# A gated cross-attention block with a quantized feed-forward: VectorE's small blocks split into single steps, repeated waits dropped, two warm-up products fewer, new engine orders

## The chip, the cores and the metric

The kernel runs on one core of a Trainium2 chip, in one launch. Five engines run their own instruction queues in order and meet only at semaphores: TensorE (PE, matrix products into PSUM), VectorE (DVE), ScalarE (ACT), GpSimd (POOL) and SyncE (SP, which here issues most DMAs). The metric is the device time in microseconds (us). A profile is of one execution; its span is the time from the first to the last instruction of the engines, and some 1.8 us of the device time lie around it.

## What is computed

Four batches of 256 rows of x (256 wide), each with a context of 512 rows. Cut to what matters:

```python
scores = layernorm(x) @ ctx.T / sqrt(256);  scores = where(mask, scores, -1e30)
x = x + tanh(g_xattn) * where(any(mask), softmax(scores) @ ctx, 0)
x = x + tanh(g_ffn) * bitlinear(gelu(bitlinear(layernorm(x), w1)), w2)
# bitlinear: activations quantized per row, 127 / max|row|, to int8;
# weights to -1, 0, 1 with the scale 1 / mean|w|; w1 is 1024x256, w2 256x1024
```

## The kernel before

**Tiles.** The 1024 rows are 8 tiles of 128 rows, t = 0 to 7; a batch b holds tiles 2b and 2b+1. Almost every step exists once for each tile or batch and is a small function (`mask_and_max(t)`, `scores_a(t)`, ...). Each engine's order is a flat list of calls, written out by hand at the end of its block; the engine takes them strictly in that order, and each call begins with waits on the semaphores of what it reads and of buffers that must be free.

**Attention, for each batch.** VectorE takes mean and variance of x (`ln1_stats`, L606), GpSimd centres it (`centre1`; VectorE for batch 0) and forms the reciprocal deviation (`ln1_rstd`). TensorE transposes x and the context into PSUM (`transpose_xs`, L851; `transpose_ctx`, L863; `transpose_first_ctx`, L870, for the two halves of batch 0). fp32 precision comes from splitting: ScalarE copies a tile out of PSUM rounded (`split_..._hi`), VectorE subtracts it from PSUM (`split_..._lo`), and TensorE multiplies three times: `scores_a` hi x hi, `scores_b` lo x hi, `scores_c` hi x lo, two products of 128x512 each. VectorE adds the mask and takes the row minimum of the negated scores (`mask_and_max`, L619), ScalarE exponentiates and sums (`exp`, L483), TensorE transposes (`transpose_E`), the result is split again (`split_ET_hi`, `split_ET_lo`) and read out in three groups of four products (`readout_a`, `_b`, `_c`). `readout_scales(b)` (L656) is a block of four small VectorE operations: the gate of the batch, the reciprocal of the softmax sums, and the product of both for each tile. `add_readout(t)` (L669) gives x1. The mask is made by ScalarE, `mask_to_bias(b)` (L461).

**Feed-forward, for each batch.** VectorE: `ln2_stats(b)` (L675); GpSimd: `centre2(t)` (L330), `ln2_rstd(b)`; VectorE: `row_absmax(b)` (L684), then `quant1_scales(b)` (L689), again a small block: the reciprocal of the maximum, two scales qscale1 (each reads that reciprocal), and the reciprocal of these. GpSimd quantizes (`quant1(t)`, L342) and forms the descale (`hidden_descale(b)`, L348). TensorE transposes q1, ScalarE copies it (`copy_q1T`), TensorE multiplies (`hidden(t)`, four products of 128x512), ScalarE applies the gelu (`gelu(t)`, L519), VectorE finds the maximum of 1025 columns of h (`hidden_absmax(t)`, L722) and its reciprocal (`quant2_scales(t)`, L728), GpSimd quantizes (`quant2(t)`, L367; for the last tile VectorE, `quant2_last`, L732). TensorE transposes (`transpose_q2`, L959), ScalarE copies (`copy_q2T`), TensorE multiplies (`ffn_out(t)`, L970, eight products of 128x256), VectorE adds (`add_ffn(t)`, L739), and SP stores each tile.

**Weights.** ScalarE sums absolute values (`weight_abs`, L494), TensorE sums over partitions (`sum_weight_abs`), VectorE forms the means (`weight_mean`, L701). ScalarE quantizes w1 (`quant_w1`, L501), GpSimd w2 (`quant_w2`); SP moves each half with a transposing DMA (`move_w1`, L267; `move_w2`, L272), and VectorE (`copy_w1T`, L716) and ScalarE (`copy_w2T`, L507) unpack.

**Warm-up.** TensorE begins with ten products of zeros, 128x512 bf16 (`WARM`, L61; L842 to L846), and puts six more between the first transpositions (`keep_warm`, L848). They use no input.

**Buffers.** PSUM has 8 banks; the tables from L243 on say which step of which tile uses which bank. Where two uses of a bank meet, a wait in TensorE's list (such as `pe.wait_ge(max_ok, 3)`) keeps the second behind the reader of the first. E, ET, h and q2 have four buffers each.

**Loads.** ScalarE's queue issues the two halves of context 0 and the gates; SP issues, in order, x(0), x(1), c(1), the mask, x(2), c(2), w1, w2, x(3), c(3). Then SP waits for the quantized weights, and at last for the results.

Of the kernel before, what the change touches and what calls it, by code (L numbers as in the profile page):

```python
# [48 lines left out]
def gated_block(nc, x, ctx_in, mask, g_xattn, g_ffn, w1, w2, out):  # L49
# [11 lines left out]
    WARM = 10  # L61

    with ExitStack() as stack:
# [101 lines left out]
        h_guard_ok = sem("h_guard_ok")  # L165
# [78 lines left out]
        KEEP_BANK = (1, 2, 1, 1, 1, 1)  # L244
        GATE_BANK = 3
        XS_BANK = (3, 5, 6, 1)
        CTX_BANK = ((0, 2), (4, 0), (7, 5), (4, 3))
        SCORE_BANK = (2, 1, 1, 3, 2, 0, 3, 4)
        PROB_BANK = (2, 4, 6, 7, 0, 7, 5, 1)
        READOUT_BANK = (0, 7, 5, 1, 1, 3, 7, 4)  # L250
        Q1_BANK = (5, 6, 3, 3)
        W_SUM_BANK = (5, 4)
        HIDDEN_BANKS = (6, 2, 0, 6, 3, 0, 3, 5)
        Q2_BANK = (2, 6, 0, 2, 1, 5, 6, 5)
        FFN_BANK = (2, 0, 7, 2, 1, 0, 6, 0)

        @block.sync
        def _(sp):
# [33 lines left out]
            move_w2(0)  # L292
            move_w1(1)
            move_w2(1)
# [11 lines left out]
        def _(pool):  # L306
# [96 lines left out]
            centre2(4)
            ln2_rstd(2)
            centre2(5)
            quant2(0)
            descale_ffn(0)
# [10 lines left out]
            hidden_descale(3)  # L418
            quant2(3)
            quant2(4)  # L420
            descale_ffn(1)
            quant2(5)
            descale_ffn(2)
            quant2(6)
# [7 lines left out]
        def _(act):  # L432
# [121 lines left out]
            exp(1)
            split_ET_hi(0)
            split_xsT_hi(2)
            split_cT_hi(2, 1)
            split_ET_hi(1)
            weight_abs(0)
            weight_abs(1)  # L560
            exp(2)
            quant_w1(0)
            exp(3)
            split_ET_hi(2)
            split_xsT_hi(3)
            split_cT_hi(3, 0)
            split_ET_hi(3)
            split_cT_hi(3, 1)
            split_c_hi(2)
            quant_w1(1)  # L570
            exp(4)
            copy_w2T(0)
            exp(5)
            mask_to_bias(3)
            split_ET_hi(4)
            split_c_hi(3)
            split_ET_hi(5)
            copy_w2T(1)
# [3 lines left out]
            gelu(0)  # L582
            split_ET_hi(6)
            split_ET_hi(7)
            copy_q1T(1)
            gelu(1)
            copy_q2T(0)
            gelu(2)
            copy_q1T(2)
            gelu(3)  # L590
# [14 lines left out]
        def _(dve):  # L605
# [542 lines left out]
```

## Time and profile before

| | us |
|---|---|
| median of three runs | 65.64 |
| lowest and highest of them | 64.07, 66.01 |
| profiled execution | 64.31 |
| its span | 62.5 |

| engine | busy us | share of the span | instructions |
|---|---|---|---|
| TensorE, products | 56.1 | 90% | 382 |
| TensorE, weight loads | 43.0 | 69% | 382 |
| VectorE | 51.6 | 83% | 152 |
| ScalarE | 50.4 | 81% | 79 |
| GpSimd | 43.1 | 69% | 74 |

TensorE's products overlap in the record, so that a busy share of 90% doesn't say that no product more would fit. Of the chain of work that ended last, VectorE holds 51%, TensorE 26%, GpSimd 9%, and 9% is "issue": time in which an engine waited for nothing that the profile shows. The granted TensorE clock, which the profile gives as a share of full speed, is 1.00 in every stretch of the page.

### The profile page before, as it was taken

To read this page: it belongs to the slowest core of one execution; us is meant where nothing else is said; L and a number is where in the kernel's file an instruction comes from. 1 tells how busy PE (TensorE), PEld (TensorE's weight loads), DVE (VectorE), ACT (ScalarE), POOL (GpSimd) and SP (SyncE) were. 2 spreads that over 40 slices of the span, in tenths; PEclk is the share of its full clock that TensorE was granted. 3 is DMA by queue.
4 is the path that set the end of the run, shared out by engine and by line. 5 is a ranking of instruction groups with operands and counts; after the bars stand their busy time and mean duration, and the time that the engine had idled before them with its cause. 6 is when DMAs were issued, how large, how long until landed. Compare 5 with 4: busy or idle time off the path is not lost.

```text
span 62.5 us, 1266 instructions
## 1 busy us (share of the span) xinstructions
PE 56.1 (90%) x382; PEld 43.0 (69%) x382; DVE 51.6 (83%) x152; ACT 50.4 (81%) x79; POOL 43.1 (69%) x74
## 2 busy tenths in 40 slices
PE   2999999999999999999999999999995299989920
PEld 0336866898989988897889856894641158769810
DVE  3129696649999999999999999999989999999530
ACT  0442999979999999999997997935988999999200
POOL 4000787892039749889888999898989998898000
PEclk9999999999999999999999999999999999999999
DMA  0799999999800008405800000000000002003742
GB/s 0 244 329 412 232 415 371 373 398 402 342 5 10 0 5 158 94 0 112 145 0 0 10 0 0 0 0 0 5 0 0 0 0 84 0 10 93 248 168 84
DMA packets 7115, 7.42 MB, mean 119 GB/s; under 512 B 3524, under 2 KB 5572, under 8 KB 7108
## 3 DMA queue, kind: packets, MB, share of 16 engines
q1 hardware_dynamic: 6816, 6.82, 33.7%
q10 hardware_dynamic: 292, 0.52, 2.5%
q8 instruction: 3, 0.05, 0.4%
q14 instruction: 4, 0.03, 0.2%
HBM read 5.51 MB, written 1.05 MB: 105 GB/s over the span
## 4 chain that ended last, share of the span: by engine, by line
DVE 51%; PE 26%; issue 9%; POOL 9%; DVEq 0%; POOLq 0%
DVE absmax L725 10%; PE psum L846 7%; DVE E L626 6%; DVE cT_lo L648 6%; DVE ET_lo L653 6%; PE psum L974 6%; POOL q L371 4%; DVE x L672 3%; DVE stats L679 3%; DVE absmax L686 3%; PE psum L859 2%; PE psum L849 2%; DVE qscale L696 2%; PE psum L889 2%; DVE readout_scale L666 2%
## 5 line engine op out<-in xcount | busy, mean ns | idle before, releaser
L725 DVE TENSOR_REDUCE absmax<-h 128x1 f32<-128x1025 f32 x8 | 9.7, 1214 | 0.0
L327 POOL TENSOR_TENSOR c_lo<-c_sb,c_hi 128x1024 fp32r<-128x1024 f32 x4 | 9.6, 2388 | 0.0
L532 ACT ACTIVATE q2T<-psum 128x1024 bf16<-128x1024 int8 x8 | 7.8, 1039 | 1.8 <-PE psum L966 1.7
L322 POOL TENSOR_SCALAR xs<-x_sb,mv 128x256 f32<-128x256 f32 x6 | 2.8, 480 | 9.2 <-DVE mv L612 9.2
L525 ACT ACTIVATE h<-psum,descale 128x1024 f32<-128x1024 f32 x8 | 8.8, 1120 | 0.4 <-POOL q L371 0.2
L371 POOL TENSOR_SCALAR q<-h,qscale 128x1024 int8<-128x1024 f32 x7 | 7.8, 1114 | 0.4
L974 PE MATMUL psum<-w2T,q2T 128*128 128x256 bf16 x64 | 8.0, 273 | 0.0
L955 PE MATMUL psum<-w1T,q1T 128*128 128x512 bf16 x32 | 7.7, 380 | 0.1
L626 DVE CUSTOM_DVE_ANT_0 E<-psum,mask_bias,rstd 128x512 f32<-128x512 f32 x8 | 6.0, 744 | 1.8 <-PE psum L903 1.3
L974 PEld LDWEIGHTS psum<-w2T,q2T 128*128 128x128 bf16 x64 | 6.0, 98 | 0.8
L485 ACT ACTIVATE E<-E,neg_max 128x512 f32<-128x512 f32 x8 | 5.9, 738 | 0.4 <-DVE neg_max L626 0.4
L889 PE MATMUL psum<-cT_hi,xsT_hi 128*128 128x512 f32 x16 | 5.7, 438 | 0.1
L931 PE MATMUL psum<-c_hi,ET_lo 128*128 128x256 f32 x32 | 5.3, 287 | 0.2 <-DVE ET_lo L653 0.2
L653 DVE TENSOR_TENSOR ET_lo<-psum,ET_hi 128x512 fp32r<-128x512 f32 x8 | 5.4, 681 | 0.0
L846 PE MATMUL psum<-warm 128*128 128x512 bf16 x10 | 4.2, 610 | 1.2 <-DVE warm L745 1.2
L896 PE MATMUL psum<-cT_hi,xsT_lo 128*128 128x512 f32 x16 | 5.3, 412 | 0.0
L903 PE MATMUL psum<-cT_lo,xsT_hi 128*128 128x512 f32 x16 | 5.3, 410 | 0.0
L919 PE MATMUL psum<-c_hi,ET_hi 128*128 128x256 f32 x32 | 5.2, 285 | 0.0
L492 ACT ACTIVATE ET_hi<-psum 128x512 fp32r<-128x512 f32 x8 | 4.9, 615 | 0.3 <-PE psum L910 0.3
L609 DVE BATCH_NORM_STATS2 stats<-x_sb 128x6 f32<-128x256 f32 x8 | 3.0, 415 | 2.5 <-DMA x_sb<-in_x_dram 2.5
L925 PE MATMUL psum<-c_lo,ET_hi 128*128 128x256 f32 x32 | 5.0, 278 | 0.0
L955 PEld LDWEIGHTS psum<-w1T,q1T 128*128 128x128 bf16 x32 | 2.8, 98 | 3.1 <-DVE x L672 0.3
(85 smaller groups left out, 144.3 us busy)
## 6 DMA issues: line engine op xcount, KB each, us to landing
w_sb<-in_L_ffn_w_dram SPq DMA_DIRECT2D x2, 1024.0 KB, 10.8
c_sb<-in_ctx_dram SPq DMA_DIRECT2D x3, 512.0 KB, 7.3
x_sb<-in_x_dram SPq DMA_DIRECT2D x4, 256.0 KB, 5.3
out_dram<-x1c SPq DMA_DIRECT2D x8, 128.0 KB, 1.8
c_sb<-in_ctx_dram ACTq DMA_DIRECT2D x2, 256.0 KB, 4.1
mask_sb<-in_mask_BxS_bk_dram SPq DMA_DIRECT2D x1, 256.0 KB, 6.2
w1m<-w1q SPq DMA_TRANSPOSE x2, 3.5
w2m<-w2q SPq DMA_TRANSPOSE x2, 2.7
```

The costliest lines, as they stand in the source:

```text
L327: pool.tensor_tensor(c_lo[:, b % 2, :, :], c_sb[:, b, :, :], c_hi[:, b % 2, :, :].bitcast(F32), ALU.subtract).then_inc(c_lo_ok, 1)
L371: pool.tensor_scalar(q2[:, t % HBUF, :], h[:, t % HBUF, 0:H], qscale2[:, t:t + 1], QMAX, ALU.mult, ALU.mult).then_inc(q2_ok, 1)
L485: act.activation(E[:, t % EBUF, :], E[:, t % EBUF, :], ACT.Exp, bias=neg_max[:, t:t + 1], scale=-1.0, accum_out=row_sum[:, t:t + 1]).then_ ...
L525: act.activation(h[:, t % HBUF, 0:H], psum[:, n:n + 2, :].rearrange("p a n -> p (a n)"), ACT.Gelu, scale=descale1[:, t:t + 1]).then_inc(ge ...
L532: act.activation(q2T[:, t % HBUF, :].rearrange("p (g i r) -> p g i r", i=2, r=P), pairs(psum[:, Q2_BANK[t], 0:H // 4]), ACT.Copy).then_inc ...
L626: dve.tensor_tensor_reduce(out=E[:, t % EBUF, :], in0=psum[:, SCORE_BANK[t], :], in1=mask_bias[:, t // RT, :], scale=rstd1[:, t:t + 1], sc ...
L653: dve.tensor_tensor(ET_lo[:, t % EBUF, :], psum[:, PROB_BANK[t], :], ET_hi[:, t % EBUF, :].bitcast(F32), ALU.subtract).then_inc(ET_lo_ok, 1)
L725: dve.tensor_reduce(absmax2[:, t:t + 1], h[:, t % HBUF, :], AX.X, ALU.max, apply_absolute_value=True).then_inc(absmax2_ok, 1)
L846: pe.matmul(psum[:, WARM_BANK, :], warm[:, 0:P], warm[:, :], start=True, stop=True)
L889: pe.matmul(psum[:, SCORE_BANK[t], :], xsT_hi[:, b % 2, k, rows], cT_hi[:, b % 2, k, :], start=(k == 0), stop=False)
L955: last = pe.matmul(psum[:, HIDDEN_BANKS[t] + n, :], q1T[:, k, t, :], w1T[:, k, n * BANK:(n + 1) * BANK], start=(k == 0), stop=(k == KD - 1))
L974: last = pe.matmul(psum[:, FFN_BANK[t], 0:D], q2T[:, t % HBUF, j * P:(j + 1) * P], w2T[:, j, :], start=(j == 0), stop=(j == HT - 1))
```

## The change

It has five parts, all in the engines' programs; the operations and their shapes stay the same, but for two warm-up products.

1. `WARM` goes from 10 to 8.
2. Two blocks of VectorE are split, so that other work can be placed between their steps. `readout_scales(b)` becomes `batch_gate(b)`, `invert_sums(b)` and `readout_scales(b)`; `quant1_scales(b)` becomes `invert_absmax1(b)`, `quant1_scales(b)` and `invert_qscale1(b)`.
3. Waits that an earlier wait of the same engine has already met are dropped (an event of the batch for its second tile, a constant that was ready at the first use).
4. The PSUM bank tables are new, and with them the waits in TensorE's list.
5. The lists of all four engines are laid out anew, and on SP `move_w2(1)` goes ahead of `move_w1(1)`.

```diff
-    WARM = 10
+    WARM = 8
@@ SP
             move_w1(0)
             move_w2(0)
+            move_w2(1)
             move_w1(1)
-            move_w2(1)
@@ VectorE
-            def readout_scales(b):
-                dve.wait_ge(gates_ok, 1)
+            def batch_gate(b):
+                if b == 0:
+                    dve.wait_ge(gates_ok, 1)
                 dve.wait_ge(mask_ok, b + 1)
                 dve.tensor_scalar(gate[:, b:b + 1], masked[:, b:b + 1], (M - 0.5) * MASKED, tanh_g[:, 0:1],
                                   ALU.is_lt, ALU.mult).then_inc(gate_row_ok, 1)
+
+            def invert_sums(b):
                 dve.wait_ge(exp_ok, RT * (b + 1))
                 dve.reciprocal(inv_sum[:, RT * b:RT * b + RT], row_sum[:, RT * b:RT * b + RT]).then_inc(inv_sum_ok, 1)
+
+            def readout_scales(b):
                 dve.wait_ge(gate_row_ok, b + 1)
                 dve.wait_ge(inv_sum_ok, b + 1)
...
+            def invert_absmax1(b):
+                dve.wait_ge(absmax1_ok, b + 1)
+                dve.reciprocal(inv_absmax1[:, RT * b:RT * b + RT], absmax1[:, RT * b:RT * b + RT])\
+                    .then_inc(inv_absmax1_ok, 1)
+
             def quant1_scales(b):
-                t = slice(RT * b, RT * b + RT)
-                dve.wait_ge(absmax1_ok, b + 1)
-                dve.reciprocal(inv_absmax1[:, t], absmax1[:, t]).then_inc(inv_absmax1_ok, 1)
                 dve.wait_ge(rstd2_ok, b + 1)
                 dve.wait_ge(inv_absmax1_ok, b + 1)
...
+            def invert_qscale1(b):
                 dve.wait_ge(qscale1_ok, RT * (b + 1))
-                dve.reciprocal(inv_qscale1[:, t], qscale1[:, t]).then_inc(inv_qscale1_ok, 1)
@@ one of the dropped waits
             def mask_and_max(t):
                 dve.wait_ge(scores_mm, t + 1)
-                dve.wait_ge(mask_ok, t // RT + 1)
-                dve.wait_ge(rstd1_ok, t // RT + 1)
+                if t % RT == 0:
+                    dve.wait_ge(mask_ok, t // RT + 1)
+                    dve.wait_ge(rstd1_ok, t // RT + 1)
```

The new lists, as far as the parts below speak of them (one line for each engine and stretch):

```text
ScalarE, front: split_first_cT_hi(0), split_c_hi(0), split_first_cT_hi(1), split_xsT_hi(0), split_c_hi(1),
  split_cT_hi(1,0), split_xsT_hi(1), split_cT_hi(1,1), tanh_gates, mask_to_bias(0), (1), (2), exp(0),
  split_cT_hi(2,0), exp(1), split_ET_hi(0), split_cT_hi(2,1), weight_abs(0), split_ET_hi(1), mask_to_bias(3), exp(2),
  split_xsT_hi(2), weight_abs(1), split_ET_hi(2), exp(3), quant_w1(0), ...
ScalarE, middle: exp(4), exp(5), quant_w1(1), split_c_hi(3), split_ET_hi(4), copy_w2T(0), split_ET_hi(5), exp(6),
  copy_q1T(0), exp(7), load_gelu, split_ET_hi(6), split_ET_hi(7), copy_q1T(1), gelu(0), gelu(1), copy_w2T(1), ...
VectorE, front: split_first_cT_lo(0), split_xsT_lo(0), split_first_cT_lo(1), ln1_stats(2), split_cT_lo(1,0), (1,1),
  mask_and_max(0), split_xsT_lo(1), mask_and_max(1), split_cT_lo(2,0), copy_gates, invert_sums(0), split_ET_lo(0),
  split_cT_lo(2,1), batch_gate(0), (1), ln1_stats(3), readout_scales(0), mask_and_max(2), (3), ...
VectorE, late: row_absmax(2), add_readout(6), invert_absmax1(2), quant1_scales(2), hidden_absmax(0), invert_qscale1(2),
  quant2_scales(0), add_readout(7), ln2_stats(3), hidden_absmax(1), row_absmax(3), quant2_scales(1), invert_absmax1(3),
  quant1_scales(3), hidden_absmax(2), quant2_scales(2), hidden_absmax(3), invert_qscale1(3), quant2_scales(3),
  hidden_absmax(4), (5), quant2_scales(4), add_ffn(0), quant2_scales(5), ..., quant2_last, add_ffn(1) to (7)
GpSimd, late: quant1(4), (5), hidden_descale(2), quant2(0), centre2(6), (7), ln2_rstd(3), quant2(1), ...
TensorE, front: ..., transpose_ctx(1,0), keep_warm(4), (5), transpose_xs(1), transpose_ctx(1,1), scores_a(0), ...
```

## Rows read from the trace of the kernel before

**Rows 1.** By stretch: length, busy PE, PEld, DVE, ACT, POOL; clock, DMA share, GB/s.

```profile
8.69:28.72 20.03, 20.03 (x135) 17.59 (x134) 17.88 (x56) 19.68 (x38) 13.98 (x19) 1.00 0.54 183
28.98:47.23 18.25, 17.92 (x118) 13.30 (x118) 17.40 (x60) 15.64 (x25) 16.41 (x29) 1.00 0.12 22
47.23:59.85 12.62, 10.48 (x95) 7.76 (x94) 11.25 (x20) 10.71 (x12) 9.84 (x17) 1.00 0.19 63
```

**Rows 2.** Timeline of TensorE, front: start us, us, line, operation xcount [idle before].

```profile
1.18 4.24 PE L846 MATMUL psum<-warm 128*128 128x512 bf16 x10 [1.18 <-DVE warm L745]
5.25 0.60 PE L874 MATMUL psum<-ident,c_sb 128*128 128x128 f32 x4
...
11.29 0.60 PE L866 MATMUL psum<-ident,c_sb 128*128 128x128 f32 x4
...
28.98 0.73 PE L889 MATMUL psum<-cT_hi,xsT_hi 128*128 128x512 f32 x2
```

**Rows 3.** Timeline of TensorE, late: a wait for q, the last three products.

```profile
49.89 0.38 PE L966 MATMUL psum<-ident,q 128*128 128x128 f16 x4 [0.86 <-POOL q L371]
...
57.07 2.78 PE L974 MATMUL psum<-w2T,q2T 128*128 128x256 bf16 x24
```

**Rows 4.** Timeline of VectorE, up to 15.18 us.

```profile
7.95 0.69 DVE L643 TENSOR_TENSOR cT_lo<-psum,cT_hi 128x512 fp32r<-128x512 f32 x1 [0.74 <-ACT cT_hi L444]
...
9.15 0.74 DVE L609 BATCH_NORM_STATS2 stats<-x_sb 128x6 f32<-128x256 f32 x2
9.81 0.30 DVE L612 BATCH_NORM_AGGREGATE mv<-stats 128x2 f32<-128x6 f32 x2
10.64 0.75 DVE L626 CUSTOM_DVE_ANT_0 E<-psum,mask_bias,rstd 128x512 f32<-128x512 f32 x1 [0.53 <-ACT mask_bias L464]
...
13.30 0.75 DVE L626 CUSTOM_DVE_ANT_0 E<-psum,mask_bias,rstd 128x512 f32<-128x512 f32 x1 [1.30 <-PE psum L903]
...
13.98 1.28 DVE L648 TENSOR_TENSOR cT_lo<-psum,cT_hi 128x512 fp32r<-128x512 f32 x2
15.18 0.15 DVE L638 COPY tanh_g<-psum 128x2 f32<-128x2 f32 x1
```

**Rows 5.** Timeline of VectorE, small blocks near 37 us.

```profile
36.31 0.15 DVE L692 RECIPROCAL inv_absmax<-absmax 128x2 f32<-128x2 f32 x1
36.56 0.33 DVE L696 TENSOR_SCALAR qscale<-rstd,inv_absmax 128x1 f32<-128x1 f32 x2
36.93 0.17 DVE L699 RECIPROCAL inv_qscale<-qscale 128x2 f32<-128x2 f32 x1
...
37.53 0.15 DVE L662 RECIPROCAL inv_sum<-row_sum 128x2 f32<-128x2 f32 x1
37.79 0.34 DVE L666 TENSOR_SCALAR readout_scale<-inv_sum,gate 128x1 f32<-128x1 f32 x2
```

**Rows 6.** Timeline of ScalarE.

```profile
9.79 0.61 ACT L464 ACTIVATE mask_bias<-mask_sb 128x512 bf16<-128x512 uint8 x1
...
16.85 1.95 ACT L497 ACTIVATE h<-w_sb 128x2048 f32<-128x2048 f32 x1
```

**Rows 7.** DMA issues, KB each, us from issue (0.72, 1.17, 5.52) to landing.

```profile
c_sb<-in_ctx_dram ACTq DMA_DIRECT2D x1, 256.0 KB, 3.7
...
c_sb<-in_ctx_dram ACTq DMA_DIRECT2D x1, 256.0 KB, 4.5
...
x_sb<-in_x_dram SPq DMA_DIRECT2D x1, 256.0 KB, 11.1
```

**Rows 8.** Timeline of GpSimd: centre2(6) and centre2(7), then the rstd.

```profile
44.51 0.94 POOL L332 TENSOR_SCALAR x1c<-x,mv 128x256 f32<-128x256 f32 x2
...
45.81 0.70 POOL L340 TENSOR_TENSOR rstd<-var,power 128x2 f32<-128x2 f32 x1
```

**Rows 9.** Timeline of VectorE, absmax of h of tile 2, last add.

```profile
47.01 1.22 DVE L725 TENSOR_REDUCE absmax<-h 128x1 f32<-128x1025 f32 x1
...
59.89 0.48 DVE L742 SCALAR_TENSOR_TENSOR x1c<-psum,descale,x 128x256 f32<-128x256 f32 x1 [0.39 <-PE psum L974]
```

More of the change, by code:

```diff
@@ L243, in gated_block @@
         WARM_BANK = 0
[L244 to L255, printed above, removed]
+        KEEP_BANK = (1, 2, 1, 1, 1, 5)
+        GATE_BANK = 5
+        XS_BANK = (3, 1, 3, 5)
+        CTX_BANK = ((0, 2), (4, 5), (4, 2), (2, 7))
+        SCORE_BANK = (0, 2, 6, 4, 1, 3, 6, 2)
+        PROB_BANK = (1, 0, 0, 4, 7, 0, 0, 2)
+        READOUT_BANK = (5, 6, 0, 1, 1, 4, 4, 5)
+        Q1_BANK = (6, 7, 4, 3)
+        W_SUM_BANK = (4, 6)
+        HIDDEN_BANKS = (5, 1, 0, 5, 3, 1, 2, 4)
+        Q2_BANK = (0, 5, 1, 1, 0, 4, 5, 4)
+        FFN_BANK = (0, 6, 7, 1, 0, 2, 1, 4)
         @block.sync
@@ L401, in _ @@
             quant1(3)
+            centre2(4)
+            centre2(5)
+            ln2_rstd(2)
             hidden_descale(1)
[L403 to L407, printed above, removed]
             quant1(4)
@@ L410, in _ @@
             hidden_descale(2)
+            quant2(0)
             centre2(6)
@@ L418, in _ @@
             hidden_descale(3)
+            descale_ffn(0)
             quant2(3)
             quant2(4)
+            quant2(5)
+            quant2(6)
             descale_ffn(1)
-            quant2(5)
             descale_ffn(2)
-            quant2(6)
             descale_ffn(3)
@@ L555, in _ @@
             split_ET_hi(0)
+            split_cT_hi(2, 1)
+            weight_abs(0)
+            split_ET_hi(1)
+            mask_to_bias(3)
+            exp(2)
             split_xsT_hi(2)
-            split_cT_hi(2, 1)
-            split_ET_hi(1)
-            weight_abs(0)
             weight_abs(1)
-            exp(2)
+            split_ET_hi(2)
+            exp(3)
             quant_w1(0)
-            exp(3)
-            split_ET_hi(2)
             split_xsT_hi(3)
+            split_c_hi(2)
+            split_ET_hi(3)
             split_cT_hi(3, 0)
-            split_ET_hi(3)
             split_cT_hi(3, 1)
-            split_c_hi(2)
+            exp(4)
+            exp(5)
             quant_w1(1)
-            exp(4)
+            split_c_hi(3)
+            split_ET_hi(4)
             copy_w2T(0)
[L573 to L576, printed above, removed]
             split_ET_hi(5)
-            copy_w2T(1)
             exp(6)
@@ L581, in _ @@
             exp(7)
-            gelu(0)
+            load_gelu()
             split_ET_hi(6)
@@ L804, in _ @@
             ln2_stats(2)
-            hidden_absmax(0)
             split_ET_lo(6)
-            quant2_scales(0)
             split_ET_lo(7)
+            invert_qscale1(1)
             row_absmax(2)
             add_readout(6)
+            invert_absmax1(2)
             quant1_scales(2)
+            hidden_absmax(0)
+            invert_qscale1(2)
+            quant2_scales(0)
             add_readout(7)
@@ L820, in _ @@
             hidden_absmax(3)
+            invert_qscale1(3)
             quant2_scales(3)
             hidden_absmax(4)
+            hidden_absmax(5)
             quant2_scales(4)
             add_ffn(0)
-            hidden_absmax(5)
             quant2_scales(5)
@@ L830, in _ @@
             quant2_scales(7)
+            quant2_last()
             add_ffn(1)
-            quant2_last()
             add_ffn(2)
```

257 lines of the change are left out of this document (143 added, 114 removed).

## The prediction, made before the changed kernel was timed

> **What bounds the kernel now.** I read the busy time by stretch first, then the timelines of VectorE, TensorE, ScalarE and GpSimd one by one, and last the DMA landings. Two engines share the bound. In the stretch from the first scores to 28.72 us TensorE is busy 20.03 of 20.03 us; from 28.98 to 47.23 it is busy 17.92 of 18.25, and to 59.85 10.48 of 12.62 [rows 1]. These busy times count overlapping matmuls: in slots (start to start) its timeline has twelve holes after 28.72, together 4.45 us, from the 0.26 ahead of 28.98 [rows 2] to a last one of 0.38 at 55.7; more than half lies after 47.2, the longest ends at 49.89, where 0.86 is a wait for q of tile 2 [rows 3]. VectorE idles in plain sight only before 13.30 us: 0.74, 0.53 and 1.30 [rows 4]. From 13.30 to 56.5 it always has something next, but not back to back: after a result that its next instruction needs there is a hole. So: TensorE's order is tight until about 29 us, VectorE's order sets the pace after it, and the last 2.6 us are three output products [rows 3].
>
> **Slots.** An instruction of VectorE that waits for nothing starts 0.08 before the recorded end of the one in front: two subtractions of 128x512 take 1.20, so 0.60 a slot [rows 4]. The small block shows the exceptions [rows 5]. The reciprocal ends at 36.46, qscale starts at 36.56: against 36.38 that is a hole of 0.18. The second qscale ends at 36.89, the reciprocal of it starts at 36.93: 0.12. inv_sum ends at 37.68, its readers start at 37.79: 0.19.
>
> **1. The split of the small blocks.** Before, each of the 4 batches pays 0.18 + 0.12 + 0.19 = 0.49. After, inv_sum is apart from its readers in all four batches (4 x 0.19 = 0.76), the reciprocal of qscale in all four (4 x 0.12 = 0.48), but the reciprocal of absmax only in batches 0 and 1 (2 x 0.18 = 0.36); in batches 2 and 3 it still stands right ahead of quant1_scales. Sum 1.60. Two reciprocals for the second quantization also move behind another instruction, about 0.1 each; one of them and the last qscale (0.12) lie behind the checkpoint I use below, so up to there the split is worth 1.60 - 0.12 + 0.10 = 1.58. The instructions stay; only holes go. Bounds: 0, where VectorE would wait for another engine at that place anyway, and 1.8.
>
> The Trainium skill, "VectorE: DVE Perf Modes", section "The DRAIN you can't avoid", says that a semaphore between chained operations costs nothing extra. Its sum would be a split that brings 0, and 64.0 us in all. The trace disagrees for these one-column instructions, by the holes just read.
>
> **2. The repeated waits.** They were met long before (an event of the batch's first tile, a weight that was ready). I cost them at 0: the sequencer runs ahead while the engine works, and mask_and_max with three waits follows without a hole where the data are there. The upper bound for one is the shortest hole read above, 0.12 [rows 5], and it would only count where the engine is dry; they are ready waits of a queue that is full, so I take 0.
>
> **3. The front.** Before, VectorE has finished the first two mask_and_max, both xsT_lo and the four cT_lo of batches 0 and 1 at 15.18 [rows 4]. After: ScalarE copies xsT_hi(0) in 7.4 to 8.0, the tanh no longer ahead of it. VectorE: xsT_lo(0) 8.0 to 8.6, cT_lo 9.2, the statistics of batch 2 (0.66 and 0.22 for the aggregates [rows 4]) 10.1, cT_lo(1,0) 10.7, cT_lo(1,1) 11.3, which needs ScalarE's copy at 10.4. The masks now come after c_hi(1), two cT_hi, xsT_hi(1) and tanh: mask 0 is ready at 11.0; now it is begun at 9.79 and ready at 10.5 [rows 6]. That would cost VectorE 0.5, but two subtractions lie in the place; without that cover the wait of 0.53 [rows 4] would be 1.0. Then mask_and_max(0) 11.3 to 12.0, xsT_lo(1) 12.6, mask_and_max(1) at 12.75 (TensorE has score 1 by then) to 13.45. All that 15.18 stood for is done at 13.5: a lead of 1.68. Its bounds: 2.57, all three idle times gone, and 0.4, if the masks hold it as they hold it now.
>
> **4. Two warm-up products fewer.** The ten take 4.07 from 1.18 to 5.25 [rows 2]: 0.427 each. Eight end at 4.6, and the first half of context 0 has landed at 0.72 + 3.7 = 4.4 [rows 7]. So its transposition begins 0.65 earlier, at first at the slow rate. The second half, issued at 1.17, lands at 5.7 [rows 7], so its transposition starts near 5.75 against 6.12. Of 0.85 removed, some 0.4 is left. TensorE then does ctx(1,1) ahead of score 0, which begins at 8.8 as before (8.69): its 0.35 [rows 2] is lead. With this TensorE reaches 28.98 about 0.8 to 0.9 ahead.
>
> **5. New orders: what VectorE waits for instead.** I followed the new orders of the four engines with these slots. New waits on VectorE up to the first hidden absmax behind the last quant1_scales: 0.5 near 14 us (inv_sum and ET_lo of tile 0 need exp(1) and ET_hi(0), which ScalarE reaches at 14.3 and 14.8); 0.3 near 16.3, because x of batch 3, issued at 5.52, lands only at 16.6 [rows 7], or near 22.5 for exp(3), one taking the place of the other; 0.35 and 0.3 near 43.5 and 44.6. The last two are GpSimd's: quant2(0), 1.1, now stands ahead of centre2(6), centre2(7) and the rstd, a chain of 2.0 (44.51 to 46.51) [rows 8]. Sum 1.5. ScalarE has weight_abs(0), 1.95 [rows 6], ahead of ET_hi(1): readout 1 can't start before 17.7, and TensorE has score 3 and readout 0 to do until 18.8, which cover it. load_gelu moves the table load ahead of two ET_hi that now wait for it; VectorE has two adds, scales and statistics to do there. SP: w2's second transposing DMA goes ahead of w1's second, which waits for quant_w1(1) at 28.8 and lands near 32.5; VectorE wants it at 34.2. Slack 1.7, cost 0.
>
> **Sum.** At hidden_absmax(2), before at 47.01 [rows 9]: 1.68 from the front, 1.58 from the holes, less 1.5 of new waits: lead 1.8, so 45.2. From there the tail is six absmax of 1.22 with their reciprocals and holes, then q2, then TensorE's products: 12.88 from 47.01 to the last add at 59.89 [rows 9]. The new order saves 0.1 on one reciprocal; quant2_last before add_ffn(1) gains nothing, since TensorE is busy with other products. Lead at the end 1.9. TensorE must give this too: 0.85 at 28.98, then 1.05 of its 4.45 of idle slots, so it isn't the limit. Profiled execution 64.31 (span 62.5, 1.8 around it): 64.31 - 1.9 = 62.4, span 60.6. The median of the runs shown, 65.64, is 1.3 above this execution, and the runs spread from 64.07 to 66.01; the forecast is in terms of the profiled one, and the upper part of the range holds that spread.
>
> **Rivals.**
> *The lead is lost on the way (64.0; within 2%).* Two scarce engines, an order fixed by hand: if the new waits are 3.1 and not 1.5, the holes have only changed their name. For it: TensorE has no idle before 28.72 [rows 1], and 1.5 of waits come from a reckoning whose slots err by some 0.05 each. Against: the lead of 1.7 at 13.5 hangs on idle times that are plain to see.
> *The clock (64.3 to 66.3; slower).* TensorE runs at its low level, 0.427 for 512 columns, during nine products and rises about 3.9 after the first [rows 2]. Eight products and transpositions may leave it low for longer. The front from 4.6 to score 0 holds six groups of transpositions of 0.44 and six products of 0.22, 3.96: at 1.2 GHz twice that, so at worst 4 us, 62.4 + 4 = 66.4, less what VectorE's waits hide. It decides from about 9 us on: each us more at the low level costs half of it, and the lead of 1.9 is gone when the rise comes 3.8 late. Against: TensorE stays busy without a pause, and the granted clock is 1.00 in each stretch after it [rows 1].
> The Trainium skill, "TensorE: Matmul & The Clock Gate", Part 4, says that transpositions don't count as TensorE activity in the way that products do; by it the low level would last past 5.1 us, which speaks against this change. In this trace products alone stood ahead of the rise, so its rows don't settle it.
> *More than forecast (61.2).* No new waits but those of GpSimd: 1.68 + 1.58 - 0.65 + 0.1 = 2.7, and 0.4 if the 0.4 of the warm-ups carries through.
>
> **How the numbers follow.** Forecast 0.55 (61.7 to 63.2), more than forecast 0.12, lead lost 0.22, clock 0.11, of which half ends slower. 2%, 1.3 us, is about what a measurement of this kernel can tell from no change; so faster means below 63.0. Forecast and more hold nearly all of it: 0.66. Same 0.25, slower 0.09. The range from 61.2 to 64.9 leaves out about 0.05 below and 0.1 above.
>
> **What would show it.** VectorE's cT_lo(2,0) at 13.5, where the tanh_g copy now begins at 15.18; no hole of 0.19 ahead of readout_scale; the absmax of h of tile 2 near 45.2; first context transposition at 4.6 and products of 0.22 behind it; q of tile 2 on TensorE near 48 instead of 49.89. Wrong, if VectorE shows waits of over 0.5 for ScalarE or TensorE between 14 and 44 us, or if the keep-warm products take 0.43.

## The result and the profile after

The changed kernel takes 63.91 us in the median of ten runs (63.64 to 65.07), the kernel before 65.12 of ten (64.07 to 66.06). Over comparable executions the ratio is 0.9934 [0.9908, 0.9959]; the medians lie further apart only because half of the runs of before (65.6 to 66.1) fell into a longer form of the same execution, which the ratio leaves out. So the change brings 0.4 us (0.0066 x 64.35), where 1.9 were forecast; that is under 2%, though the interval excludes 1. The profiled execution agrees: span 61.9 instead of 62.5.

Busy time by stretch, columns as in [rows 1]:

```profile
8.69:28.72 20.03, 20.03 (x138) 17.80 (x136) 18.49 (x61) 19.55 (x42) 14.88 (x19) 1.00 0.56 189
28.98:47.23 18.25, 17.49 (x120) 13.15 (x119) 17.52 (x55) 16.23 (x23) 15.27 (x28) 1.00 0.09 18
47.23:59.30 12.07, 10.46 (x97) 7.62 (x94) 10.76 (x22) 10.30 (x12) 9.75 (x18) 1.00 0.16 56
```

TensorE is still busy throughout the first stretch. In the chain that ended last VectorE fell from 51% to 27%; GpSimd (11%) and DMA (10%) hold a share of it now.

TensorE's front, as [rows 2]:

```profile
1.17 3.59 PE L878 MATMUL psum<-warm 128*128 128x512 bf16 x8 [1.17 <-DVE warm L761]
4.56 1.06 PE L906 MATMUL psum<-ident,c_sb 128*128 128x128 f32 x4
5.42 0.71 PE L881 MATMUL psum<-warm 128*128 128x512 bf16 x2
...
7.84 0.66 PE L898 MATMUL psum<-ident,c_sb 128*128 128x128 f32 x4 [0.40 <-DMA c_sb<-in_ctx_dram]
...
9.55 0.70 PE L922 MATMUL psum<-cT_hi,xsT_hi 128*128 128x512 f32 x2
```

The eight warm-up products end in time for the first half of context 0 at 4.56, as forecast (4.6). Its four transpositions then take 0.86 a group, against 0.44 for the same group at 6.62 (next start 7.05): TensorE is still at its low rate and leaves it between 5.4 and 6.0 (its two keep-warm products take 0.54 to the next start, where one alone takes 0.22 at 6.40). Then c(1), which SP issued at 1.64, lands only 6.1 later, and `transpose_ctx(1,0)` waits 0.40 for it. Score 0 begins at 9.55, where 8.8 was forecast.

VectorE's timeline, first at the places of [rows 4] and [rows 5], then up to [rows 9]:

```profile
13.55 0.75 DVE L630 CUSTOM_DVE_ANT_0 E<-psum,mask_bias,rstd 128x512 f32<-128x512 f32 x1 [0.51 <-PE psum L938]
...
14.24 0.69 DVE L652 TENSOR_TENSOR cT_lo<-psum,cT_hi 128x512 fp32r<-128x512 f32 x1
...
15.19 0.17 DVE L669 RECIPROCAL inv_sum<-row_sum 128x2 f32<-128x2 f32 x1 [0.19 <-ACT E L487]
15.68 0.69 DVE L657 TENSOR_TENSOR ET_lo<-psum,ET_hi 128x512 fp32r<-128x512 f32 x1 [0.32 <-ACT ET_hi L494]
...
34.97 0.15 DVE L701 RECIPROCAL inv_absmax<-absmax 128x2 f32<-128x2 f32 x1
35.05 1.11 DVE L733 TENSOR_SCALAR w1T<-w1m 128x1024 bf16<-128x1024 int16 x1
36.08 0.32 DVE L708 TENSOR_SCALAR qscale<-rstd,inv_absmax 128x1 f32<-128x1 f32 x2
36.32 0.15 DVE L669 RECIPROCAL inv_sum<-row_sum 128x2 f32<-128x2 f32 x1
...
37.17 0.32 DVE L675 TENSOR_SCALAR readout_scale<-inv_sum,gate 128x1 f32<-128x1 f32 x2
...
45.21 0.69 DVE L696 TENSOR_REDUCE absmax<-x1c 128x2 f32<-128x512 f32 x1 [0.43 <-POOL x1c L332]
...
46.28 0.34 DVE L708 TENSOR_SCALAR qscale<-rstd,inv_absmax 128x1 f32<-128x1 f32 x2 [0.18 <-POOL rstd L340]
46.53 1.21 DVE L741 TENSOR_REDUCE absmax<-h 128x1 f32<-128x1025 f32 x1
...
59.26 0.48 DVE L758 SCALAR_TENSOR_TENSOR x1c<-psum,descale,x 128x256 f32<-128x256 f32 x1 [0.39 <-PE psum L1014]
```

What stood at 15.18 in [rows 4] is done at 14.24, a lead of 0.94, not 1.68. Waits for ScalarE follow, 0.19 and 0.32. Near 35 us the holes are gone: other work stands between the reciprocal of absmax (34.97) and qscale (36.08), and between inv_sum (36.32) and its readers (37.17). But one filler, the copy of w1T, takes 1.11 us. At 45.21 and 46.28 GpSimd is waited for, 0.43 and 0.18. The absmax of h of tile 2 starts at 46.53, 0.48 ahead of [rows 9] (forecast 1.8), the last add 0.63 ahead.

GpSimd's timeline: the subtraction beside the copy, and the chain that VectorE waits for (compare [rows 8]):

```profile
33.47 2.41 POOL L327 TENSOR_TENSOR c_lo<-c_sb,c_hi 128x1024 fp32r<-128x1024 f32 x1
...
42.41 0.65 POOL L353 TENSOR_SCALAR descale<-inv_qscale,rstd,k 128x1 f32<-128x1 f32 x2 [0.37 <-DVE inv_qscale L713]
43.03 1.11 POOL L373 TENSOR_SCALAR q<-h,qscale 128x1024 int8<-128x1024 f32 x1
...
45.54 0.70 POOL L340 TENSOR_TENSOR rstd<-var,power 128x2 f32<-128x2 f32 x1
```

And the copy in the kernel before, timelines of VectorE and of GpSimd:

```profile
33.69 0.44 DVE L718 TENSOR_SCALAR w1T<-w1m 128x1024 bf16<-128x1024 int16 x1
```

```profile
33.67 1.19 POOL L332 TENSOR_SCALAR x1c<-x,mv 128x256 f32<-128x256 f32 x2
34.83 2.38 POOL L327 TENSOR_TENSOR c_lo<-c_sb,c_hi 128x1024 fp32r<-128x1024 f32 x1
```

Before, the copy ran beside `centre2(2)` and (3), took 0.44, and the two centrings took 1.19, not the 0.94 of [rows 8]. After, it meets the subtraction c_lo(3): this runs from 33.47 to 35.88, and the copy, begun at 35.05, ends at 36.16, which is 0.28 after it. That is a wait for GpSimd that no semaphore makes and no column of waits shows: it is inside the 1.11 that VectorE counts as busy. The description of the chip at the head of this document says that the engines meet only at semaphores; these rows show a second place where two of them meet.

### The profile page after: what moved, and what is told of

Same layout as the page of the kernel before. It is cut to its first block, busy times and chain, and to the rows that moved or that the text cites. A ratio compares the mean times of both kernels' runs of the same rounds, so it can differ in the third digit from the quotient of the medians.

```text
span 61.9 us, 1217 instructions
## 1 busy us (share of the span) xinstructions
PE 55.4 (89%) x380; PEld 42.6 (69%) x380; DVE 51.6 (83%) x152; ACT 50.7 (82%) x80; POOL 42.8 (69%) x74
## 2 busy tenths in 40 slices
DMA packets 7114, 7.42 MB, mean 120 GB/s; under 512 B 3524, under 2 KB 5572, under 8 KB 7108
## 3 DMA queue, kind: packets, MB, share of 16 engines
HBM read 5.51 MB, written 1.05 MB: 106 GB/s over the span
## 4 chain that ended last, share of the span: by engine, by line
DVE 27%; PE 25%; ACT 13%; POOL 11%; DMA 10%; issue 8%; SPq 1%; DVEq 0%
DMA c_sb<-in_ctx_dram 10%; PE psum L1014 10%; ACT h L499 6%; POOL q L373 5%; DVE E L630 5%; DVE ET_lo L657 4%; DVE absmax L696 3%; PE psum L994 3%; DVE x L682 3%; PE psum L1005 3%; ACT E L487 3%; PE psum L898 2%; ACT ET_hi L494 2%; DVE stats L689 2%; PE psum L938 2%
## 5 line engine op out<-in xcount | busy, mean ns | idle before, releaser
L332 POOL TENSOR_SCALAR x1c<-x,mv 128x256 f32<-128x256 f32 x8 | 3.8, 479 | 1.7 <-DVE mv L692 1.5
L945 PE MATMUL psum<-ident,E 128*128 128x128 f32 x32 | 4.7, 274 | 0.0
```

## Experiments

Each run is given as its median, the number of runs, and the ratio to the kernel before with its 95% interval. Where nothing else is said the edit is made on the kernel after. A profile is of one execution, and the fronts of these executions differ: with the same front program, mask_and_max(1) starts between 12.90 (h1_clo) and 13.65 (e3_invq). So positions late in two profiles are compared only with their fronts beside them.

### A port that two engines share

**e4_w1T: the copy behind `add_readout(4)`.**

```diff
-            copy_w1T(1)
             quant1_scales(1)
             invert_sums(3)
             add_readout(4)
+            copy_w1T(1)
```

> The changed kernel with copy_w1T(1) moved behind add_readout(4), out of the time in which GpSimd runs its 2.4 us subtraction (33.47 to 35.88). Theory B: the copy took 1.11 us instead of 0.43 because GpSimd held the memory port that a fast VectorE copy shares; here it takes 0.43 and hidden(0) still starts near 36.6. Time: up to 0.5 us faster if VectorE is the bound at 36 us, 0 if GpSimd is. Rival: the copy waits for its DMA (w1, second half, issued at 29.79); then it is 0.43 wherever it is late enough, but the record at the old place would show a wait and not a long operation.

Measured: 63.15 us (6), 0.9805 [0.9757, 0.9852], 0.76 faster than after, more than the 0.5 expected. Its VectorE and GpSimd:

```profile
35.73 0.41 DVE L733 TENSOR_SCALAR w1T<-w1m 128x1024 bf16<-128x1024 int16 x1
```

```profile
33.33 2.40 POOL L327 TENSOR_TENSOR c_lo<-c_sb,c_hi 128x1024 fp32r<-128x1024 f32 x1
35.83 1.12 POOL L344 TENSOR_SCALAR q<-x1c,qscale 128x256 int8<-128x256 f32 x2
```

The copy begins as the subtraction ends (35.73) and takes 0.41. In the profile the absmax of h of tile 2 stands at 45.83, 0.70 ahead of after. Of this 0.22 is the front (mask_and_max(2) at 18.02 instead of 18.24). The other 0.48 is the 0.70 that the copy is shorter, less a hole of 0.18 that is open again, because the copy no longer stands between the reciprocal of absmax (34.76) and qscale (35.02). What GpSimd does beside it now, quant1, takes 1.12 for two instead of 0.94: the delay goes both ways, but here a short copy costs GpSimd 0.2 where a long subtraction costs VectorE 0.7.

**h1_clo: take the other party away.** The copy stays where it was, c_lo(3) goes behind quant1(3).

```diff
             ln2_rstd(1)
-            split_c_lo(3)
             quant1(2)
             quant1(3)
+            split_c_lo(3)
```

> The changed kernel with GpSimd's subtraction of batch 3 (split_c_lo(3)) behind quant1(3) instead of ahead of quant1(2), and copy_w1T(1) where the change has it. Theory B: the copy at 35 us now meets no subtraction and takes 0.42 us instead of 1.11 to 1.18, at the same place in VectorE's list. The time is no test here: the subtraction ends some 2 us later, and TensorE's readout_b(6) will wait for it, so no gain or a loss up to 1 us. Rival (the copy is long because of its place, its input just landed): 1.1 again.

Measured: 64.34 us (12), 1.0014 [0.9992, 1.0036]. VectorE and GpSimd:

```profile
34.64 0.41 DVE L733 TENSOR_SCALAR w1T<-w1m 128x1024 bf16<-128x1024 int16 x1
```

```profile
35.28 0.94 POOL L344 TENSOR_SCALAR q<-x1c,qscale 128x256 int8<-128x256 f32 x2 [2.12 <-DVE qscale L708]
36.18 2.38 POOL L327 TENSOR_TENSOR c_lo<-c_sb,c_hi 128x1024 fp32r<-128x1024 f32 x1
```

At the same place in VectorE's list the copy takes 0.41 with nothing beside it. The kernel is even some 0.5 slower than after for it, because GpSimd now idles for 2.12 ahead of quant1(2) and does the 2.38 of the subtraction later. So the collision is shown by either party; only moving the copy pays.

Up to 33 us this kernel has the orders of after, and its execution had a better front, which shows how far a lead is carried:

```profile
12.90 0.75 DVE L630 CUSTOM_DVE_ANT_0 E<-psum,mask_bias,rstd 128x512 f32<-128x512 f32 x1 [0.33 <-PE psum L938]
...
15.03 0.69 DVE L657 TENSOR_TENSOR ET_lo<-psum,ET_hi 128x512 fp32r<-128x512 f32 x1 [0.32 <-ACT ET_hi L494]
...
16.71 0.75 DVE L612 BATCH_NORM_STATS2 stats<-x_sb 128x6 f32<-128x256 f32 x2
```

c(1) landed 0.6 sooner than in after (5.5 after its issue) and TensorE was fast from 4.9 on, so mask_and_max(1) starts at 12.90, 0.65 ahead of after. The whole 0.65 is still there at ET_lo(0) (15.03 against 15.68). Then VectorE meets the landing of x(3) (issued at 5.71, 11.0 later, so 16.71): the statistics start only 0.41 ahead (after: 17.12), and 0.41 is what reaches mask_and_max(2) (17.83) and the copy (34.64).

**e6_w1T0: a second collision.** `copy_w1T(0)` is moved forward, behind `split_cT_lo(3,0)`, beside c_lo(2).

> The changed kernel with copy_w1T(0) moved into GpSimd's 2.4 us subtraction of batch 2 (behind split_cT_lo(3, 0), near 28.3 us), a second collision beside the one of copy_w1T(1). Theory B: the copy takes from 28.4 to the end of the subtraction at 29.5, so 1.0 us or more instead of 0.42, and the kernel is 0.5 to 0.7 us slower. Rival (the long second copy had another cause): 0.42 and no difference.

Measured: 64.93 us (12), 1.0082 [1.0050, 1.0113], 1.0 slower than after (expected 0.5 to 0.7).

```profile
28.17 1.47 DVE L733 TENSOR_SCALAR w1T<-w1m 128x1024 bf16<-128x1024 int16 x1
```

```profile
26.94 2.41 POOL L327 TENSOR_TENSOR c_lo<-c_sb,c_hi 128x1024 fp32r<-128x1024 f32 x1
```

The copy takes 1.47 and ends at 29.64, the subtraction at 29.35: again 0.29 after it. In the profile the kernel loses 0.9: the copy's excess of 1.05 and a new wait of 0.35 for TensorE at 32.84, less 0.34, because the other copy now meets only the end of its subtraction and takes 0.77 instead of 1.11, and with 0.14 of a better front.

The same holds wherever a trace of these runs has a copy that begins inside a subtraction, seven times in six kernels: it takes between 0.77 and 1.47, by where it begins, and ends 0.28 or 0.29 after the subtraction.

The Trainium skill, "SBUF — State Buffer", section "SBUF: two separate sides", says that VectorE, in its fast modes for two ports, and GpSimd share a pair of ports as an exclusive lock: whoever starts first holds it for the whole instruction, the other is blocked fully. For a copy that begins inside a subtraction the traces agree (0.28 or 0.29 after its end; 0.41 in h1_clo without it). The other way they show GpSimd's pairs longer by 0.18 (e4_w1T) and 0.25 (before), less than the 0.41 and 0.44 of the copies; so a block for the copy's whole length isn't shown there.

### What the holes are worth

**e2_whole: the small blocks whole again in the new order.** Each block stands where `readout_scales` or `quant1_scales` stood, all else is as after. For quant1_scales(1) and readout_scales(3):

```diff
-            invert_absmax1(1)
             copy_w1T(1)
+            invert_absmax1(1)
             quant1_scales(1)
-            invert_sums(3)
+            invert_qscale1(1)
             add_readout(4)
             add_readout(5)
+            batch_gate(3)
+            invert_sums(3)
             readout_scales(3)
```

> The changed kernel with the two kinds of small VectorE blocks whole again (gate, reciprocal of the sums and scales together; reciprocal of absmax, qscale and its reciprocal together), each at the place of its main step; all else as changed. Theory A: ScalarE (14 to 33 us) and GpSimd (42 to 49 us) set the pace, so the 1.6 us of holes in VectorE are mostly slack: 0 to 0.5 us slower. Rival, the prediction's term: the holes are worth 1.6 us and the new order gave them back; then 1.2 to 1.6 us slower, above 65.1.

Measured: 65.35 us (6), 1.0146 [1.0096, 1.0196], 1.44 slower than after; absmax of h of tile 2 at 47.89 (after 46.53). Both profiles have mask_and_max(2) at nearly the same time (18.27 and 18.24), so the 1.36 at the absmax is lost behind it. The prediction's term for the split, 1.58, is nearly met, but the edit changes more than the holes: it holds that of e3_invq below, which gives 0.3 back, and the copy meets less of the subtraction (0.82 instead of 1.11). So 1.4 is a lower estimate of what the split is worth in this order. The run does not part the holes themselves from the steps' new places.

**h3_whole_w1T: whole blocks, and the copy moved as in e4_w1T.**

> The changed orders with the small blocks whole, and copy_w1T(1) behind add_readout(4). With e2 and e4 it makes a square of split and collision. Theory: the copy took 0.82 there, so 0.4 us faster than the kernel with whole blocks (65.35), 64.9, and still above the kernel before (64.3): the new orders alone are no gain, and the split is worth 1.4 us or more in them. Rival: the new orders lost only by the collision; then at or under 64.3.

Measured: 65.02 us (5), 1.0129 [1.0098, 1.0159]; the copies take 0.56 and 0.43. So the new orders without the split are slower than the kernel before, collision or not, and with the copy moved the split is worth 65.02 - 63.15 = 1.9 (2.1 by the two ratios; the same reserve holds for the edit).

**s1_split_only: the kernel before with its blocks split, the steps spread over neighbouring instructions.**

```diff
+            batch_gate(1)
             ln2_stats(0)
+            invert_sums(1)
+            split_ET_lo(2)
             readout_scales(1)
-            split_ET_lo(2)
             mask_and_max(4)
```

(and so for the other batches and for quant1_scales)

> The kernel before with nothing but the two small blocks of VectorE split and their steps one operation apart: inv_sum away from its readers in all batches, the reciprocal of qscale behind the next operation in all, the reciprocal of absmax away from qscale in batches 0 to 2. Holes removed: 4 x 0.19 + 4 x 0.12 + 0.18 + 2 x 0.08 = 1.4 us. Theory C (after the run with the blocks whole): VectorE is the bound and a hole in it is worth about its length in either order, so 1.1 to 1.4 us faster than the kernel before. Rival: the holes count only in the new order, because in the old one VectorE then waits for TensorE, which has no idle before 28.72; then under 0.5 us.

Measured: 64.62 us (12), 1.0008 [0.9967, 1.0049]: nothing. VectorE's timeline:

```profile
41.88 0.69 DVE L690 TENSOR_REDUCE absmax<-x1c 128x2 f32<-128x512 f32 x1 [0.49 <-POOL x1c L332]
...
47.21 0.33 DVE L702 TENSOR_SCALAR qscale<-rstd,inv_absmax 128x1 f32<-128x1 f32 x2 [0.18 <-POOL rstd L340]
47.47 1.21 DVE L734 TENSOR_REDUCE absmax<-h 128x1 f32<-128x1025 f32 x1
```

The time of the holes comes back as waits for GpSimd: 0.49 and 0.18 here, and 0.42 at 35.64 for x1c of the batch before. The absmax of h of tile 2 stands at 47.47, behind even [rows 9], but this execution had the later front, mask_and_max(1) at 13.89 against 13.30 in [rows 4]. Counted from there it is 33.58 against 33.71 us, so 0.13 of the 1.4 is left. (Later rows of this execution aren't used: the clock fell, see the last section.)

**s2_split_pool: the same, with GpSimd's part of the new order.** On GpSimd both centrings go ahead of ln2_rstd, for batches 1 and 2, and hidden_descale(1) behind them.

> The kernel before with the split alone, and in GpSimd's list the order of the changed kernel for batches 1 and 2: both centre2 of a batch ahead of its ln2_rstd (1.1 us), and hidden_descale(1) behind them. Theory E: the split alone brought nothing because VectorE, its holes gone, then waited for GpSimd's centre2 (0.42 and 0.49 us in its profile); with this the waits are gone and the split pays: 0.6 to 1.0 us faster than the kernel before. Rival: the split is hidden by TensorE, then no difference, and the waits turn up at a wait for a product.

Measured: 64.31 us (12), 0.9946 [0.9908, 0.9985]: 0.35 gained, expected were 0.6 to 1.0.

```profile
43.02 1.20 DVE L734 TENSOR_REDUCE absmax<-h 128x1 f32<-128x1025 f32 x1
...
45.37 0.69 DVE L690 TENSOR_REDUCE absmax<-x1c 128x2 f32<-128x512 f32 x1 [0.95 <-POOL x1c L332]
...
46.69 1.21 DVE L734 TENSOR_REDUCE absmax<-h 128x1 f32<-128x1025 f32 x1
```

VectorE reaches the absmax of h of tile 1 at 43.02 (before 44.27), 1.25 ahead, and then waits 0.95 for x1c, to start the absmax of h of tile 2 at 46.69. The split works as costed until about 43 us; from there GpSimd's chain decides. So a hole has no price of its own: 0 in the old order, 1.4 or more in the new one, and 0.35 for split and GpSimd order together (GpSimd's order alone was not run).

### The front

**e1_warm10 and e5_b_warm8: `WARM` alone, in either kernel.** The first is after with 10 products, the second before with 8.

> The changed kernel with ten warm-up products again. Theory A (from the trace after): the front waits for context 1, which lands at 7.79 us, so the warm-ups are not on the path: first context transposition near 5.2 instead of 4.56, context 1 at 7.8 as before, time within 0.1 us of the changed kernel. Rival: eight warm-ups brought the 0.4 us that the prediction gave them; then 0.4 us slower, 64.3. Second rival: eight leave the clock low for longer, then ten are faster.

> The kernel before with eight warm-up products and nothing else. Theory D: the front is then held by the landing of context 1 (6.9 to 7.8 us) and of the mask (8.3), so 0 to 0.3 us faster. Rival 1 (the prediction's term): 0.4 us faster. Rival 2: the clock rises later with eight, slower by up to 1 us; then the keep-warm products take 0.43 each in the profile.

Measured: e1_warm10 64.45 us (12), 0.9981 [0.9933, 1.0030]; by the ratios 0.3 slower than after, but the two intervals overlap. e5_b_warm8 64.58 (12), 0.9989 [0.9953, 1.0026], nothing. In the old order TensorE's context transposition starts at 4.56 with eight, but c(1) landed 5.9 after its issue, its transposition starts at 7.57 (before 7.42), and mask_and_max(1) at 13.29 (before 13.30). With ten in the new order mask_and_max(1) starts at 13.97, 0.42 behind after, and the last add is 0.47 behind. TensorE's front in this run:

```profile
1.17 4.45 PE L878 MATMUL psum<-warm 128*128 128x512 bf16 x10 [1.17 <-DVE warm L761]
5.41 1.04 PE L906 MATMUL psum<-ident,c_sb 128*128 128x128 f32 x4
6.26 0.62 PE L881 MATMUL psum<-warm 128*128 128x512 bf16 x2
```

The first four transpositions take 0.85 behind ten products too, and the rate rises only near 6.3. With eight, e2_whole has 0.46 for the same group:

```profile
4.67 0.63 PE L906 MATMUL psum<-ident,c_sb 128*128 128x128 f32 x4
5.13 0.59 PE L881 MATMUL psum<-warm 128*128 128x512 bf16 x2
```

The two extremes also have eight. In e6_w1T0 the rate rises during the last warm-up product (the next start is 4.43), in e3_invq the second group of transpositions still takes 0.85 (next start 7.12):

```profile
1.18 3.31 PE L878 MATMUL psum<-warm 128*128 128x512 bf16 x8 [1.18 <-DVE warm L761]
```

```profile
6.27 1.01 PE L906 MATMUL psum<-ident,c_sb 128*128 128x128 f32 x4
```

So the rise came between 4.2 and 7.1 with eight and between 5.0 (before) and 6.5 (s1_split_only) with ten. In these executions the number of products doesn't order it, and one profile says little about it.

**f1_front and f2_front_x3: a longer lead at 13 us.** f1_front is e4_w1T with score 1 ahead of `transpose_ctx(2,0)` and the gates on TensorE; f2_front_x3 also loads x(3) ahead of w1.

```diff
             scores_c(0)
+            scores_b(1)
+            scores_c(1)
             pe.wait_ge(cT_lo_ok, 3)
             transpose_ctx(2, 0)
-            scores_b(1)
             pe.wait_ge(cT_lo_ok, 4)
             broadcast_gates()
-            scores_c(1)
@@ f2_front_x3 alone
             load_c(2)
+            load_x(3)
...
-            load_x(3)
             load_c(3)
```

> The changed kernel with copy_w1T(1) at its better place, and in TensorE's front the transposition (2, 0) and the broadcast of the gates (together 0.7 us) behind score 1 instead of ahead of it. Theory F: a lead in the front cannot pass ln1_stats(3), whose x lands at 16.6 to 16.9 us, by more than 0.2 us: mask_and_max(1) 0.4 to 0.6 us earlier, mask_and_max(2) 0.1 to 0.2 earlier, time 0 to 0.2 us under the kernel with the moved copy (63.15). Rival, the prediction's step 3: the lead is carried, 0.4 to 0.6 us faster.

> As f1, and x of batch 3 is loaded ahead of w1 and w2. Theory F: the floor of 16.7 us is gone, ln1_stats(3) waits for nothing, mask_and_max(2) 0.4 to 0.5 us earlier than in the kernel with the moved copy, 62.7. Rival: ScalarE (weight_abs(0) for 1.9 us ahead of ET_hi(1)) is the next floor and there is no gain over f1; or w1 now lands later than weight_abs(0) wants it and all is slower.

Measured: f1_front 63.22 us (6), 0.9811 [0.9761, 0.9861], as e4_w1T; f2_front_x3 62.95 (6), 0.9769 [0.9705, 0.9834].

```profile
12.88 0.74 DVE L630 CUSTOM_DVE_ANT_0 E<-psum,mask_bias,rstd 128x512 f32<-128x512 f32 x1
...
15.30 0.69 DVE L657 TENSOR_TENSOR ET_lo<-psum,ET_hi 128x512 fp32r<-128x512 f32 x1 [0.60 <-ACT ET_hi L494]
```

mask_and_max(1) starts at 12.88 (e4_w1T 13.33), but ET_lo(0) only at 15.30 (15.46): of 0.45 ahead, 0.16 is left, the rest is a wait of 0.60 for ET_hi(0). ScalarE has exp(1) earlier, at 13.70 instead of 14.12, but the transposition of E of tile 0 starts at 14.03 on TensorE in both kernels, and ET_hi(0) waits for it. The statistics then start at 16.76, where x(3) has just landed (issued at 5.88, 10.9 later), so its landing is the next limit. My number for f1_front (no gain) held; its reason, x(3) late, was only half of it.

In f2_front_x3 x(3) lands before 12. The statistics start at 16.42, earlier than x(3) lands where w1 and w2 are loaded ahead of it (16.6 to 16.9), and mask_and_max(2) at 17.53 (f1_front 17.89). The lead itself is partly of this execution: TensorE's low rate ended sooner, and `transpose_ctx(1,0)` starts at 7.41 instead of 7.73. The 0.27 less in the time lies within the overlap of the intervals.

### The waits, GpSimd's chain, and the sum

**e7_waits: all repeated waits put back.**

> The changed kernel with all the repeated waits put back. Theory: 0, within 0.15 us, since they are met when the queue reaches them and the sequencers run ahead. Rival: each costs up to 0.05 us where its engine is tight; of the 40 on VectorE and TensorE that would be up to 1 us slower.

Measured: 63.80 us (6), 0.9897 [0.9853, 0.9941], the last add at 59.26 as in after, with a front 0.14 ahead and a copy 0.07 longer. They cost nothing that these runs could tell.

**e3_invq: `invert_qscale1(2)` right behind `quant1_scales(2)`, ahead of the absmax of 1.2.**

```diff
             quant1_scales(2)
-            hidden_absmax(0)
             invert_qscale1(2)
+            hidden_absmax(0)
```

> The changed kernel with one step moved: the reciprocal of qscale of batch 2 right behind quant1_scales(2), ahead of the 1.2 us absmax of h. Theory A: GpSimd waits 0.37 us at 42.4 for exactly this reciprocal, and its queue from there to quant2(2) at 49.5 is without a hole that matters and releases TensorE; so 0.3 us faster, 63.6, with the hole of 0.12 us back in VectorE. Rival (VectorE is the bound there): 0 to 0.1 us slower.

Measured: 63.58 us (6), 0.9859 [0.9806, 0.9912], 0.3 faster than after, as expected. This opens a hole of 0.12 on VectorE again and ends the 0.37 for which GpSimd's descale waits at 42.41; descale and quant2(0) now follow quant1 without a pause (42.22, 42.90). With quant1 0.19 later than in after (41.30 against 41.11), x1c is still ready sooner, and VectorE takes it at 45.10 with no wait, where after waits 0.43 until 45.21. The last add stands at 59.16, 0.10 ahead of after, though the front was 0.10 behind.

**g1_both: e3_invq and e4_w1T together.**

> The changed kernel with both single moves: copy_w1T(1) behind add_readout(4), and the reciprocal of qscale of batch 2 right behind quant1_scales(2). They act at different places (35 us on VectorE, 42 us on GpSimd), so the gains should add: 0.75 and 0.3, 62.8. Rival: the first only brings VectorE to a wait for GpSimd, then no more than the first alone, 63.15.

Measured: 63.58 us (6, from 62.8 to 64.6), 0.9804 [0.9720, 0.9888]. The last add stands at 58.30 (e4_w1T 58.58), so the profile adds 0.28; the times scatter too much to say so, and the ratio is that of e4_w1T.

**h2_all: f2_front_x3 and e3_invq together.**

> All moves that helped in one kernel: copy_w1T(1) behind add_readout(4), the reciprocal of qscale of batch 2 early, score 1 ahead of the transposition (2, 0) and the gates, x of batch 3 ahead of w1. Theory: 62.6, 0.3 under the kernel without the reciprocal's move (62.95), which is the gain that this move showed alone. Rival: the moves act on one chain and don't add, 62.95.

Measured: 62.52 us (6), 0.9754 [0.9713, 0.9794], the last add at 57.80. It is the fastest version, 1.4 below after with no operation changed: the copy moved, one reciprocal moved back, score 1 and x(3) forward.

## Why the prediction was right or wrong

The time lay in the range, but the range (61.2 to 64.9) holds the time of before too, so that says little. The gain was forecast as 1.9 and is 0.4. Compared at the absmax of h of tile 2, where 1.8 were forecast and 0.48 are there:

- **Step 1, the holes: right.** 1.58 forecast, 1.4 or more by e2_whole. What it didn't say is the condition: in the old order the same split is worth 0 (s1_split_only).
- **Step 2, the waits: right,** 0 (e7_waits).
- **Step 3, the front: 1.68 forecast, 0.94 measured. The first step that failed.** Score 0 was put at 8.8 and began at 9.55. The step silently took c(1) to land as in the trace of before, 5.3 after its issue; it took 6.1 (1.64 + 6.1 = 7.74), and TensorE ran slow until 5.4 to 6.0. That much of this is chance of one execution is shown by h1_clo: with the same front program, c(1) after 5.5 and TensorE fast from 4.9, mask_and_max(1) starts at 12.90, where 12.75 was forecast. But a lead of 1.68 wouldn't have arrived whole either: of the 0.65 that h1_clo is ahead of after, x(3) takes 0.24 at 16.71. The prediction had this wait, at 0.3, as one of its own.
- **Step 4, the warm-up:** 4.6 and the slow first group right for this execution; about 0.3 in the new order, not clear of noise (e1_warm10), 0 in the old one (e5_b_warm8), 0.4 forecast to be left.
- **Step 5, new waits: the listed ones right, one missing. The second step that failed.** Near 14 us 0.19 + 0.32 (forecast 0.5), for exp(3) at 23.43 0.32 (0.3), for GpSimd 0.43 and 0.18 (0.35 and 0.3): 1.44 in all against 1.5. Missing is the copy of w1T. I followed the orders with slots that don't depend on what runs beside them; the copy went from 0.44 to 1.11, 0.67 more. The row that could have warned was in the trace of before: centrings at 1.19 instead of 0.94 under the same copy.

With the measured terms for all but the holes: 0.94 + 1.58 - 1.44 - 0.67 = 0.41, where 0.48 was found. The holes would have to be 1.65 to fill it, so 1.58 was well sized. Of the 1.3 that went missing the copy took about half, the front the other half. The rival "the lead is lost on the way" had the result (within 2%), by 3.1 of waits; its mechanism holds in part: 1.44 + 0.67 = 2.1, of which a third is no wait. Neither of the two signs that were to show the prediction wrong could catch this: VectorE had no wait over 0.5 for ScalarE or TensorE between 14 and 44 us, a blocked copy is not counted as a wait, and the keep-warm products took 0.54 for two and 0.22 for one, not 0.43 each. TensorE's order was not the limit, its longest wait for q is still 0.82 and ends at 49.61 (forecast near 48):

```profile
49.61 0.38 PE L1005 MATMUL psum<-ident,q 128*128 128x128 f16 x4 [0.82 <-POOL q L373]
```

The clock rival didn't decide: in after the low rate lasted until 5.4 to 6.0 instead of 5.0, but no loss of its size came of it. The prediction read the 3.9 us to the rise from one trace; the others have 3.0 to 5.9.

## What to carry to other kernels

When an instruction moves, look at what the other engines run at its new place, not only at its queue: a fast copy of VectorE beside a long two-input operation of GpSimd cost more here (0.67) than three of the holes that it was meant to fill (0.18, 0.12, 0.19). Price a hole by the engine that is waited for next; cross out the holes in a trace and ask who is late then. Carry a lead only as far as the next releaser has it too, be it a load. And don't read the size of a front effect from one execution: here the same front differed by 0.75.

## What the runs showed of the hardware

- A VectorE copy 128x1024 from int16 to bf16 takes 0.41 to 0.44, but ends 0.28 to 0.29 after a GpSimd subtraction that began ahead of it (seven cases, 0.77 to 1.47 in all). The trace books the blocked time as busy.
- The first rate of TensorE ended between 4.2 us (e6_w1T0) and 7.1 us (e3_invq) in executions with the same front and eight warm-up products, between 5.0 and 6.5 with ten. In before and e6_w1T0 only products stood ahead of the rise, in most others transpositions too.
- The same 512 KB load, issued at the same place, landed after 5.3 to 6.1 us; the loads ahead of it are the same in all of them.
- In the profiled execution of s1_split_only the granted clock fell late in the kernel. The windows:

```profile
46.00:50.00 4.00, 2.78 (x17) 1.10 (x15) 3.69 (x9) 3.65 (x5) 3.73 (x7) 1.00 0.00 0
50.00:52.00 2.00, 1.45 (x8) 0.74 (x9) 1.93 (x6) 2.00 (x3) 2.00 (x4) 0.78 0.00 0
52.00:54.00 2.00, 2.00 (x6) 0.73 (x5) 1.73 (x3) 1.27 (x2) 1.82 (x4) 0.50 0.19 66
```

TensorE was busy for 2.78 of the 4 us from 46 on, with idle times of 0.41, 0.49 and 0.86 up to 50.55, and from 52 to 54 the clock was 0.50, the level of 1.2 GHz; from 54 to 56 it was 0.86. In the profiled execution of before TensorE had nearly the same idle times, 0.50, 0.49 and 0.86 up to 49.89, and its clock stayed at 1.00. So these idle times alone don't explain the fall. What set it off was not tried.
